# Gate and up weights held in f16, y in two scaled f16 parts, the convolution kernel one step later

### What is the reference?

```python
# two residual layers on x (64, 32, 512)
W = L0_cond_weights[itok_B_0_15]                    # (64, 32, 32), picked by condition
y = einsum('bct,bcd->bdt', x, W)                    # mix the channels
hidden = silu(y @ (gate_t * gate_s[:, None]).T) * (y @ (up_t * up_s[:, None]).T)
x = x + hidden @ (down_t * down_s[:, None]).T       # FF = 1792; the three weights are int32 in -1, 0, 1
K = 2 * einsum('hn,hnl->hl', Ct, exp(P)).real       # convolution kernel, from log_dt, C, log_A_real, A_imag
v = (irfft(rfft(x, n=1024) * rfft(K, n=1024))[..., :512] + x * D[:, None]) * mask
a, b = quantize_fp8(v, input_scale), quantize_fp8(w, weight_scale)     # each times its scale again
x = x + quantize_fp8(a @ b.T, output_scale)
```

### Which lines change?

Gate and up get a tensor of their own in f16, and the down weights one in fp32r; the transfers turn the int32 values into these types. Gate and up come in 9 transfers (pairs of steps in the middle), down in 7 of two steps each. For f16 y is scaled by a power of two: ScalarE sums the squares of x and of the mixing weights, TensorE multiplies and adds these sums, VectorE makes the power of two from the bits of the result, and its inverse goes into the gate and up scales. The mix writes its columns in the order of the rows, so that both parts of y are read from PSUM without gaps. The convolution kernel and the work that hangs on it move from step 7 to step 8. Four down products of tile 1 move into steps 8 to 11.

```diff
+UP_LOADS = [(0, 1), (1, 2), (2, 4), (4, 6), (6, 8), (8, 10), (10, 12), (12, 13), (13, 14)]
+Y_MIN, Y_MAX = 2.0 ** -80, 2.0 ** 100
+Y_SCALE_BITS = 202.0 * 2 ** 23
+INVERSE_BITS = 254.0 * 2 ** 23
...
-        w_all = sb("ffn_weights", [P, NJ, 3, 512], F32R)
-        gate_w, up_w = (w_all[:, :, n, :].rearrange("p j (k f) -> p j k f", k=KT) for n in range(2))
-        down_w = w_all[:, :, 2, :]
-        h_hi, h_lo = (w_all[:, :, 0, n * ROWS:(n + 1) * ROWS] for n in range(2))
+        up_all = sb("gate_up_weights", [P, NJ, 2, 512], F16)
+        gate_w, up_w = (up_all[:, :, n, :].rearrange("p j (k f) -> p j k f", k=KT) for n in range(2))
+        down_w = sb("down_weights", [P, NJ, 512], F32R)
+        h_hi, h_lo = (sb(n, [P, NJ, ROWS], F32R) for n in ("hidden_high", "hidden_low"))
...
-        y_hi = sb("y_hi", [P, KT, ROWS], F32R)
-        y_lo = sb("y_lo", [P, KT, ROWS], F32R)
+        y_hi = sb("y_hi", [P, KT, ROWS], F16)
+        y_lo = sb("y_lo", [P, KT, ROWS], F16)
+        x_square, w_square = sb("x_square", [P, G]), sb("w_square", [P, 1])
+        y_bound, y_half, y_scale, y_unscale = (sb(n, [P, 1]) for n in ("y_bound", "y_half", "y_scale", "y_unscale"))
+        ffn_scales = sb("ffn_scales", [P, 2 * NJ])
...
-        def groups_of(ps):
-
-            return ps[:, :].rearrange("p (g n) -> p g n", g=G)[:, :, 0:MIX_COLS].rearrange("p g (q b) -> p g q b", b=GB)
-
-        def rows_of_groups(y, k):
-            return y[:, k, :].rearrange("p (q g b) -> p g q b", g=G, b=GB)
-
+        def mixed(ps, g):
+
+            return ps[:, :].rearrange("p (z q g b) -> p g z q b", z=2, q=H, g=G)[:, g, :, :, :]
...
-        LOADED_AHEAD = 8
-
         WARM_START, WARM_CONV = 61, 12
-        BOUND_AT, KERNEL_AT = 4, 7
-        DOWN_BETWEEN, TURN_AT = 6, 12
+        BOUND_AT, KERNEL_AT = 4, 8
+        LAST_IN_LOOP = range(8, 12)
+        DOWN_BETWEEN, TURN_AT = 8, 12
...
+            def load_gate_up(n):
+                first, end = UP_LOADS[n]
+                pool.dma_start(up_all[:, first:end, :, :].rearrange("p j n f -> p j (n f)"),
+                               weights[first:end, :, :].rearrange("j p f -> p j f")).then_inc(s_w[n], 16)
+
+            def load_down(n):
+                pool.dma_start(down_w[:, 2 * n:2 * n + 2, :].rearrange("p j f -> p (j f)"), down[n, :, :]).then_inc(s_wd[n], 16)
...
-            pool.dma_start(w_all[:, 0, 0:2, :], weights[0, :, 0:2, :]).then_inc(s_w[0], 16)
-            for j in range(1, LOADED_AHEAD):
-                load_weights(j)
-                if j == 1:
-                    pool.dma_start(w_all[:, 0, 2, :], weights[0, :, 2, :]).then_inc(s_wd, 16)
+            for n in range(5):
+                load_gate_up(n)
+                if n > 0:
+                    load_down(n - 1)
...
-            ahead = [lambda j=j: load_weights(j) for j in range(LOADED_AHEAD, NJ)]
-            loads = {0: (ahead[0],), 1: (load_w1,), 2: (ahead[1],), 3: (ahead[2],), 4: (ahead[3],), 5: (ahead[4],), 6: (ahead[5],),
+            loads = {0: (lambda: load_gate_up(5),), 1: (load_w1,), 2: (lambda: load_down(4),), 3: (lambda: load_gate_up(6),),
+                     4: (lambda: load_down(5),), 5: (lambda: load_gate_up(7),), 6: (lambda: load_gate_up(8), lambda: load_down(6)),
                      7: (load_late,)}
...
+            act.wait_ge(s_cw, 16)
+            A(abs_xr[:, 0, 0:H * COND], cond_in[:, 0:H * COND], ACT.Square, accum_out=w_square[:, :]).then_inc(s_sq, 1)
+            for g in range(G):
+                act.wait_ge(s_x[g], 16)
+                A(squares[:, g, :], x_in[:, g, :], ACT.Square, accum_out=x_square[:, g:g + 1]).then_inc(s_sq, 1)
+            act.wait_ge(s_ysc, 1)
             for k in range(KT):
                 act.wait_ge(s_mix, k + 1)
-                A(rows_of_groups(y_hi, k), groups_of(mix_banks[k]), ACT.Copy).then_inc(s_yhi, 1)
-
-            work_before = {7: (kernel_out,)}
-            work_before.update({8 + m: (lambda m=m: w1_rounders(m),) for m in range(KT)})
+                A(y_hi[:, k, :], mix_banks[k][:, 0:ROWS], ACT.Copy, scale=y_scale[:, :]).then_inc(s_yhi, 1)
+
+            work_before = {8 + m: (lambda m=m: w1_rounders(m),) for m in range(KT)}
+            work_before[KERNEL_AT] = (kernel_out,) + work_before[KERNEL_AT]
...
+            def y_scales():
+
+                dve.wait_ge(s_ybd, 1)
+                step(V.tensor_scalar(y_bound[:, :], pg[1][:, 0:1], Y_MIN, Y_MAX, ALU.max, ALU.min))
+                step(V.tensor_scalar(y_half[:, :].bitcast(I32), y_bound[:, :].bitcast(I32), -0.5, Y_SCALE_BITS, ALU.mult, ALU.add))
+                V.tensor_scalar(y_scale[:, :].bitcast(I32), y_half[:, :].bitcast(I32), EXP_MASK, None, ALU.bitwise_and).then_inc(s_ysc, 1)
+                dve.wait_ge(s_ysc, 1)
+                step(V.tensor_scalar(y_unscale[:, :].bitcast(I32), y_scale[:, :].bitcast(I32), -1.0, INVERSE_BITS, ALU.mult, ALU.add))
+                V.tensor_scalar(ffn_scales[:, :], gate_up_in, y_unscale[:, :], None, ALU.mult).then_inc(s_fsc, 1)
+                dve.wait_ge(s_fsc, 1)
+
             def mixed_low():
                 for k in range(KT):
                     dve.wait_ge(s_yhi, k + 1)
-                    V.tensor_tensor(rows_of_groups(y_lo, k), groups_of(mix_banks[k]),
-                                    rows_of_groups(y_hi, k).bitcast(F32), ALU.subtract).then_inc(s_ylo, 1)
+                    V.scalar_tensor_tensor(y_lo[:, k, :], mix_banks[k][:, 0:ROWS], y_scale[:, :],
+                                           y_hi[:, k, :], ALU.mult, ALU.subtract).then_inc(s_ylo, 1)
...
+            y_scales()
             mixed_low()
             side_work = {0: (ssm_angles, ssm_phases, scale_factors, ssm_step_decay_start), 1: (ssm_step_decay, ssm_output_gain),
                          2: (ssm_reduce,), 3: (ssm_scale, channel_gain), 4: (ssm_factors,), 5: (static_mask,),
-                         7: (kernel_skip, kernel_parts, lambda: w1_exponents(0))}
+                         7: (lambda: w1_exponents(0),)}
             side_work.update({8 + m: (lambda m=m: w1_rounded(m), lambda m=m: w1_exponents(m + 1)) for m in range(KT - 1)})
             side_work[7 + KT] = (lambda: w1_rounded(KT - 1),)
+            side_work[KERNEL_AT] = (kernel_skip, kernel_parts) + side_work[KERNEL_AT]
...
+            def bound_y(g):
+
+                pe.wait_ge(s_sq, g + 2)
+                ins = M(pg[1][:, 0:1], x_square[:, g:g + 1].to_broadcast([P, P]), w_square[:, :], start=(g == 0), stop=(g == G - 1))
+                if g == G - 1:
+                    ins.then_inc(s_ybd, 1)
+
             def mix():
 
                 for g in range(G):
                     pe.wait_ge(s_x[g], 16)
                     pe.wait_ge(s_bd, g + 1)
                     for k in range(KT):
-                        last = M(mix_banks[k][:, g * P:(g + 1) * P], x_in[:, g, k * P:(k + 1) * P], mix_w[:, g, :],
+                        last = M(mixed(mix_banks[k], g), x_in[:, g, k * P:(k + 1) * P], mix_w[:, g, :],
                                  start=True, stop=True)
                         if g == G - 1:
                             last.then_inc(s_mix, 1)
+                    if g > 0:
+                        bound_y(g - 1)
+                bound_y(G - 1)
...
+                if j in LAST_IN_LOOP:
+                    down_proj(last, j - LAST_IN_LOOP[0])
+            for j in range(len(LAST_IN_LOOP), DOWN_BETWEEN):
```

More of the change, by code:

```diff
@@ L79, in columns, with build_program @@
         start += size
-def build_program(nc, x_mix, int_in, cond_w, weights, consts, params, late, w1, out):
+def build_program(nc, x_mix, int_in, cond_w, weights, down, consts, params, late, w1, out):
     kpad = nc.dram_tensor("conv_kernel_padded", [PARTS, NHS, KPAD, HS], F16, kind="Internal")
@@ L101, in build_program @@
         param = sb("param", [P, sum(PARAM_COLS.values())])
-        ssm_par, skip, gate_sc, up_sc, scale_in = (param[:, columns(PARAM_COLS, n)] for n in PARAM_COLS)
+        ssm_par, skip, gate_in, up_in, scale_in = (param[:, columns(PARAM_COLS, n)] for n in PARAM_COLS)
+        gate_up_in = param[:, columns(PARAM_COLS, "gate_s").start:columns(PARAM_COLS, "up_s").stop]
         par = ssm_par.rearrange("p (a h) -> p a h", a=5)
@@ L134, in build_program @@
         x1 = sb("x1", [P, TILES, T])
+        squares = x1[:, :, :].rearrange("p a t -> p (a t)").bitcast(BF16).rearrange("p (g t) -> p g t", g=G)
         abs_x = sb("abs_x", [P, T], BF16)
@@ L201, in build_program @@
         s_w1l = sem("w1_loaded")
-        s_w = [sem(f"weights_loaded{n}") for n in range(NJ)]
-        s_wd = sem("first_down_weights_loaded")
+        s_w = [sem(f"gate_up_weights_loaded{n}") for n in range(len(UP_LOADS))]
+        s_wd = [sem(f"down_weights_loaded{n}") for n in range(NJ // 2)]
         s_zk = sem("kernel_zeros_made")
@@ L209, in build_program @@
         s_mix = sem("mix_done")
+        s_sq = sem("x_squares_summed")
+        s_ybd = sem("y_bound_summed")
+        s_ysc = sem("y_scale_ready")
+        s_fsc = sem("ffn_scales_ready")
```

(24 more changed lines are left out.)

### Where does the old version spend its time?

One profiled execution on the slowest core, in us unless ns is written; L12 is line 12 of the kernel. 1 busy time (PEld: TensorE's weight loads), 2 busy tenths in 40 slices (PEclk: granted clock), 3 DMA queues, 4 the chain that ended last, 5 costly groups with the idle time before them and its releaser, 6 DMA issues.

```text
span 80.4 us, 1940 instructions; the slowest of 8 cores (80.1 to 80.7 us)
## 1 busy us (share of the span) xinstructions
PE 70.7 (88%) x715; PEld 63.8 (79%) x715; DVE 58.0 (72%) x190; ACT 31.9 (40%) x83; POOL 30.7 (38%) x61
## 2 busy tenths in 40 slices
PE   5997699909999998999999997799999999999720
PEld 5996699809999996999999986586877989988510
DVE  0499854798899799825988989835658859965760
ACT  0600042391312903269593260565415243247420
POOL 5199320093748936085540422476006024000000
PEclk9999999996599999999999999999999999999999
DMA  0979999999999999999999967999998300000042
GB/s 5 261 112 259 335 290 340 338 336 324 316 339 345 348 315 345 299 342 350 324 333 335 313 211 131 180 218 273 388 404 346 151 4 8 0 0 0 0 181 80
DMA packets 5497, 19.06 MB, mean 237 GB/s; under 512 B 1256, under 2 KB 1648, under 8 KB 5360
## 3 DMA queue, kind: packets, MB, share of 16 engines
q0 software_dynamic: 2448, 12.91, 50.6%
q1 hardware_dynamic: 2320, 5.20, 23.1%
q10 hardware_dynamic: 720, 0.83, 4.2%
HBM read 16.28 MB, written 0.57 MB: 210 GB/s over the span
## 4 chain that ended last, share of the span: by engine, by line
PE 34%; DVE 32%; DMA 9%; ACT 9%; issue 9%; POOL 2%; ACTq 1%; DVEq 0%; POOLq 0%
PE acc L991 10%; DMA x_in<-x_mix 9%; PE ps_gate L1045 4%; PE ps_up L1045 4%; DVE x_in L615 4%; PE acc L1059 3%; PE ps_misc L1059 3%; DVE w_q L829 3%; POOL ffn_weights L375 2%; ACT w_exp L520 2%; PE acc L968 2%; PE ps_gate L977 2%; DVE w_raw L828 2%; PE ps_misc L968 2%; DVE w_exp L822 2%
## 5 line engine op out<-in xcount | busy, mean ns | idle before, releaser
L375 POOL TENSOR_TENSOR ffn_weights<-x_in,ffn_weights 128x256 fp32r<-128x256 f32 x13 | 11.1, 852 | 17.0 <-ACT ffn_weights L481 17.0
L991 PE MATMUL acc<-ffn_weights 128*128 128x512 f32 x56 | 16.0, 408 | 1.3 <-POOL ffn_weights L375 1.2
L991 PEld LDWEIGHTS acc<-ffn_weights 128*128 128x128 f32 x56 | 9.7, 193 | 3.3 <-issue 2.2
L977 PEld LDWEIGHTS ps_gate<-y_hi,ffn_weights 128*128 128x128 f32 x56 | 8.9, 197 | 3.5 <-DMA ffn_weights<-weights 2.1
L481 ACT ACTIVATE ffn_weights<-x_in 128x256 fp32r<-128x256 f32 x14 | 5.8, 413 | 14.4 <-DVE x_in L615 14.4
L977 PE MATMUL ps_gate<-y_hi,ffn_weights 128*128 128x256 f32 x56 | 9.7, 295 | 1.9 <-DMA ffn_weights<-weights 1.9
L615 DVE SCALAR_TENSOR_TENSOR x_in<-ps_up,param,x_in 128x256 f32<-128x256 f32 x14 | 6.7, 480 | 5.3 <-ACT x_in L477 5.3
L977 PE MATMUL ps_up<-y_hi,ffn_weights 128*128 128x256 f32 x56 | 9.8, 299 | 0.0
L977 PE MATMUL ps_up<-y_lo,ffn_weights 128*128 128x256 f32 x56 | 9.2, 289 | 0.0
L977 PE MATMUL ps_gate<-y_lo,ffn_weights 128*128 128x256 f32 x56 | 9.0, 283 | 0.0
L977 PEld LDWEIGHTS ps_up<-y_hi,ffn_weights 128*128 128x128 f32 x56 | 8.0, 198 | 0.6 <-DVE x_in L615 0.4
(11 more groups left out here) (176 smaller groups left out, 124.9 us busy)
## 6 DMA issues: line engine op xcount, KB each, us to landing
ffn_weights<-weights POOLq DMA_DIRECT2D x13, 768.0 KB, 12.4
toep<-conv_kernel_padded SPq DMA_DIRECT2D x8, 256.5 KB, 5.8
toep<-toep SPq DMA_DIRECT2D x8, 256.0 KB, 3.9
w_raw<-w POOLq DMA_DIRECT2D x1, 1024.0 KB, 11.9
late_in<-late POOLq DMA_DIRECT2D x1, 832.0 KB, 10.5
x_in<-x_mix SPq DMA_DIRECT2D x2, 256.0 KB, 4.9
x_in<-x_mix ACTq DMA_DIRECT2D x2, 256.0 KB, 7.5
ffn_weights<-weights POOLq DMA_DIRECT2D x1, 512.0 KB, 7.7
```

Of the source, the lines that this page charges most:

```text
L375: nc.gpsimd.tensor_tensor(h_lo[:, j, :], act_h[:, j % HBUFS, :], h_hi[:, j, :].bitcast(F32), ALU.subtract).then_inc(s_hlo, 1)
L977: last = M(ps[:, 0:ROWS], w[:, j, k, :], (y_hi, y_lo)[part][:, k, :], start=(part == 0 and k == 0), stop=(part == 1 and k == KT - 1))
L991: last = M(acc[tt][:, :], h[:, j, tile_cols(tt)], down_w[:, j, :], start=(j == 0 and part == 0), stop=(j == NJ - 1 and part == 1))
```

### What were the times without the change?

| what | value |
|---|---|
| time, median of 3 | 82.66 us |
| profiled execution | 82.98 us, span 80.7 us on its slowest core |
| busy: PE, DVE, ACT, POOL | 70.7, 58.0, 31.9, 30.7 us |
| chain that ended last | PE 34%, DVE 32%, DMA 9%, ACT 9%, issue 9% |
| granted clock | 0.978 to 1.000, by core |
| software DMA queue | 12.91 MB, 50.6% of 16 engines |

### Faster or slower?

Change in run time: +4.4%.

The changed kernel takes 86.64 us (median of 4 runs, 86.05 to 87.7) where the kernel before took 82.75 us beside it: a ratio of 1.0442, 95% interval 1.0371 to 1.0512, 3.9 us slower. The forecast was 83.6 us, range 82.1 to 84.8: the right side, but much too little. In some executions, whatever the kernel, the cores of one die show a lower granted clock and the time is longer; the ratios in this document leave such executions out, here the one of 87.7 us.

The account below looks back on a forecast made before the run. VectorE's chain until about 34 us, then nearly continuous TensorE with VectorE's rounding of w1 and 30 down matmuls, bound the kernel; 82.66 + 2.6 (later start, later convolution kernel) - 1.6 (moved downs) = 83.6 us, range 82.1 to 84.8.

Parts of the forecast that it names:

- the right side: Whole kernel: slower, chance 0.60, against faster 0.27 and within 0.3% 0.13.
- The wait, forecast at 1.9 us: At the front: y_hi, the first hidden product and everything on VectorE behind it start about 1.9 us later.
- Given back, forecast at 1.6 us: Loop's end: four pairs of down matmuls leave the burst, up to 1.9 us, of which 1.6 us counted as saved.
- the run of 30: Behind the loop: 30 down matmuls back to back after the rounding of w1, 7.34 us, 0.245 us each.
- 82.66 + 2.6 - 1.6: Whole kernel: 82.66 us, plus 2.6 us delay at the last hidden products, less 1.6 us back, given as 83.6 us.
- The later convolution kernel, forecast at 0.7 us: Step 8: its copies come behind a later step and ahead of the rounding, an estimated 0.7 us more on VectorE.
- The weights: Cheaper, earlier weights can't return the later start: TensorE's two waits for weights lie off VectorE's chain; f16 may save TensorE a little.

### Why was the prediction right about the side and wrong about the size?

**The main cause.** The changed kernel took 86.64 us, the kernel before 82.75 us beside it (ratio 1.0442). With the scale of y fixed, so that nothing is computed for it or waits for it, and all else of the change left in, it took 84.07 us beside 83.04 us (1.013). About 70% of the loss, 3.1 of 4.4%, is the wait for the scale of y, with the work that makes it, and what this wait does to TensorE's clock. Put into the kernel before by itself, that wait costs 2.4 us (85.45 beside 83.04, 1.0308). The two runs fit: 1.0308 times 1.013 is 1.0442.

**The wait, forecast at 1.9 us: right in its mechanism, a little short.** y_hi, the first part of y, must wait for the whole mix, the bound's matmuls and three dependent VectorE operations. Counted from the mix of the second piece of x this is 2.11 us on every core: 0.63 for the rest of the mix, 0.81 for the bound's matmuls and 0.67 for VectorE and the hand-overs, where the forecast had 0.6, 0.5 and 0.8. That the mean start moved by 1.85 us, from 10.97 to 12.82, so near the forecast, is luck: the mix began 0.26 us earlier in that execution. It was also right that nothing hides this: the chain from the first hidden product to about 34 us is VectorE's, and with the wait alone in the kernel before, the residual product came as long after the first hidden product (42.55 us) as without it.

**The clock: the step that was missing.** The forecast held TensorE's matmuls at their old speed: it put nothing for the clock, and gave no reason. In the wait TensorE has nothing for 1.30 us, and on six of eight cores its granted clock then went from 1.00 to 0.50, from 2.4 to 1.2 GHz, through the rest of step 0. Two cores that started y_hi at the same 12.96 us came to their first hidden product at 16.43 us (clock kept) and 17.58 us (clock fallen). With 22 small matmuls put into the wait the clock stayed at 1.00, and the kernel took 85.37 us beside 83.04 (1.029 against 1.0442): 1.3 us. The Trainium skill, "TensorE: Matmul & The Clock Gate", Part 1, has back-to-back matmuls start every N / 1.2 GHz at the low clock and every N / 2.4 GHz plus about 2.5 ns at the high one, which gives an estimate of 213 and 109 ns for 256 columns. This trace agrees: 0.85 and 0.44 us for four. For modeling, the same part of the Trainium skill's page puts the penalty of the clock's ramp under 1% of a typical kernel's span. Here, where the clock fell inside the kernel, filling the wait gave back 1.5% of the time, and the measurement decides.

**Given back, forecast at 1.6 us: wrong.** Four pairs of down matmuls moved into the loop were to shorten the run of 30 behind it, which the forecast read as what sets the end of the loop. Before and after, the first residual product follows VectorE's low part of the last hidden values by 1.45 us, and the matmuls that turn the residual for the convolution follow it by 4.1 us; TensorE had filled that time with down matmuls of the other tile. With eight matmuls fewer there, it stood still for 0.83 and 0.93 us instead. With the four pairs put back behind the loop the ratio was 1.042, the same as 1.0442 within the noise. (In the forecast's own sums, eight matmuls at 0.245 us are 1.96 us, not 1.9, and 82.66 + 2.6 - 1.6 is 83.66.)

**The later convolution kernel, forecast at 0.7 us: right by the trace, not by the time.** From the hidden product of step 6 to the first rounded piece of w1 the change takes 7.49 us, with the kernel back in step 7 it takes 6.89, on all cores. The time with the kernel back in step 7 (86.29 beside 82.54, 1.0429) doesn't resolve it.

**The sum.** Mean start of y_hi 1.85, then 0.17 from y_hi to the first hidden product (3.47 us with the clock kept, before 3.30), the clock 1.15, the later kernel 0.6, and 0.3 between the first hidden and the residual product: 4.1 us, measured 3.9. On the mean of the eight cores, two of which kept the clock, the clock costs 0.82 us; the sum is then 3.7 us, by which the residual product came later on the mean (56.87 to 60.57 us). The 0.17 is not the wait: with the scale fixed it was 3.47 us too. ScalarE's four operations for y_hi take 1.58 instead of 1.21 us. Of the 0.3 no run shows the cause; it is there with the scale fixed, and not with the wait alone in the kernel before, so it came with f16 gate, up and y or with their transfers. The forecast had 2.6 for what these rows without the clock make 2.9, left out 1.15, and took off 1.6 that didn't come: these three make up its 3 us too little.

**The weights.** That f16 weights would not return the loss was right, for a stronger reason than the one given, that TensorE's waits for weights lie off VectorE's chain. The forecast took their transfers for cheaper and earlier; they weren't. HBM read 16.28 MB in both kernels and the software queue kept the DMA engines busy for 50.6% and 50.0% of the span. TensorE's wait for weights (1.9 us before, on the slowest core) went away only because TensorE came later. With the scale fixed it was back: 1.4, 3.3 and 2.9 us on cores 0, 4 and 7.

### What carries over to other kernels?

A new dependence is priced twice: by its own length, and by what the engine that stands still does afterwards; where TensorE has to wait on the path, look at its granted clock in the stretch that follows, and where the wait can't go, try cheap matmuls in it, as here, where 22 of them kept the clock at 1.00. Before counting moved work as saved time, find the last operation that the next stage waits for; here it was on VectorE, and TensorE's long run of matmuls was only filling. Count what a casting transfer reads, not only what it writes: here half the bytes on chip saved the gate and up transfers nothing.

### What did the runs show of the hardware that was not expected?

The fall of the clock is not certain: after the same 1.3 us without work six cores of one execution fell and two didn't. Nor does it always cost. In the kernel before, core 1 had nearly nothing for TensorE from 16 to 18 us (0.09 us busy), and its windows then show the same fall (busy times of PE, PEld, DVE, ACT and POOL, then the granted clock, the DMA share and GB/s):

```profile
18.00:20.00 2.00, 2.00 (x13) 2.00 (x14) 1.79 (x9) 0.26 (x1) 0.86 (x2) 0.71 1.08 332
20.00:22.00 2.00, 2.00 (x9) 1.81 (x9) 1.79 (x9) 0.78 (x2) 1.39 (x5) 0.50 1.06 314
```

Its hidden products of steps 1 and 2 came at 19.51 and 23.26 us, those of core 0, which kept its clock, at 19.44 and 23.22: there VectorE set the pace.

The transfers that turn int32 into f16 were no faster than those into fp32r. The software queue from 8 to 40 us (packets, MB, share of 16 engines), before and after:

```profile
q0 software_dynamic: 2010, 10.53, 104.5%
```

```profile
q0 software_dynamic: 2583, 7.14, 104.2%
```

The engines are full in both, while the megabytes, counted as they arrive, fall by a third. Over the whole kernel the queue kept them busy for about 41 and 42 us (50.6% of 80.7 and 50.0% of 84.7). And f16 made the matmuls themselves little faster: groups of four of 256 columns start 0.47 us apart in fp32r and 0.44 us in f16.
